# Transformer layer on eight cores: the output's last token tiles finished one by one, the last heads turned on TensorE, and DMA pieces at the start

**Trace summary.** How to read it: one execution, slowest core, us unless ns; L and a number is a source line. 1 busy time by engine, 2 the same in 40 slices (tenths; PEclk the granted TensorE clock), 3 DMA queues, 4 the chain that set the end, 5 groups by cost and what they waited for, 6 DMA issues and landing times.

```text
span 358.6 us, 7094 instructions; the slowest of 8 cores (355.1 to 358.6 us)
## 1 busy us (share of the span) xinstructions
PE 326.6 (91%) x2747; PEld 193.8 (54%) x2747; DVE 288.7 (81%) x640; ACT 230.7 (64%) x422; POOL 40.9 (11%) x61
## 2 busy tenths in 40 slices
PE   6398999999999999999999999999999699395995
PEld 2388885654454454434544454345455356295985
DVE  2969967999999999999999999975965934535673
ACT  6584435810568878888898888888655476431380
POOL 5000000000022112000100020011560112101000
PEclk9679999999999999999999999999999899978998
DMA  6959999996100000000001014002742000000101
GB/s 149 208 96 113 132 132 136 128 126 144 38 5 5 31 32 24 12 32 3 3 2 32 2 32 130 3 3 64 192 138 81 3 0 12 21 0 3 58 0 58
DMA packets 18097, 21.36 MB, mean 60 GB/s; under 512 B 5748, under 2 KB 11732, under 8 KB 17904
## 3 DMA queue, kind: packets, MB, share of 16 engines
q1 hardware_dynamic: 17992, 20.89, 29.9%
q10 hardware_dynamic: 72, 0.03, 0.0%
HBM read 10.44 MB, written 3.06 MB: 38 GB/s over the span
## 4 chain that ended last, share of the span: by engine, by line
PE 66%; DVE 18%; DMA 7%; issue 4%; ACT 2%; SPq 1%; POOL 0%; POOLq 0%; DVEq 0%; ACTq 0%
PE ps_acc L1584 21%; PE ps_s L1557 16%; PE ps_m L1541 9%; DVE sums_masked L1332 5%; DMA qs<-q_marks_scr 4%; PE ps_acc L1862 2%; DMA x<-in_x 2%; PE ps_acc L405 2%; PE ps_s L231 1%; PE ps_s L232 1%; PE ps_s L233 1%; DVE maxes L1325 1%; PE ps_m L1616 1%; PE ps_s L1511 1%; PE ps_m L1613 1%
## 5 line engine op out<-in xcount | busy, mean ns | idle before, releaser
L1249 ACT ACTIVATE probs<-ps_s 128x512 f32<-128x512 f32 x288 | 155.8, 596 | 49.8 <-PE ps_s L1557 46.0
L1325 DVE TENSOR_REDUCE maxes<-ps_m 128x2 f32<-128x1024 f32 x80 | 96.7, 1220 | 4.0 <-PE ps_m L1541 3.5
L1584 PE MATMUL ps_acc<-probs,vs 128*32 128x256 f32 (+1 forms) x1280 | 92.1, 370 | 1.3 <-ACT acc_sb L1284 0.9
L1557 PE MATMUL ps_s<-qs,ks 58*128 58x512 f32 (+3 forms) x384 | 75.8, 413 | 0.0
L1332 DVE CUSTOM_DVE_ANT_0 sums_masked<-ps_m,window 128x512 f32<-128x512 f32 (+1 forms) x128 | 73.3, 620 | 2.2 <-PE ps_m L1541 0.4
L1541 PE MATMUL ps_m<-ks,qs 56*128 56x512 f32 (+3 forms) x416 | 65.0, 354 | 2.9 <-DVE maxes L1332 1.2
L1557 PEld LDWEIGHTS ps_s<-qs,ks 58*128 58x128 f32 x384 | 35.7, 185 | 52.3 <-ACT probs L1249 45.2
L1584 PEld LDWEIGHTS ps_acc<-probs,vs 128*32 128x32 f32 x1280 | 26.8, 108 | 37.8 <-issue 23.5
L1215 POOL TENSOR_SCALAR_AFFINE_SELECT probs<-probs 128x512 f32<-128x512 f32 x32 | 19.9, 635 | 234.8 <-ACT probs L1249 234.8
L1541 PEld LDWEIGHTS ps_m<-ks,qs 56*128 56x128 f32 x416 | 36.9, 186 | 15.8 <-DVE maxes L1332 6.3
L405 PE MATMUL ps_acc<-w_o 128*128 128x512 f32 x52 | 20.7, 461 | 0.0
(11 more groups left out here) (149 smaller groups left out, 414.2 us busy)
## 6 DMA issues: line engine op xcount, KB each, us to landing
ks<-parts SPq DMA_DIRECT2D x36, 128.0 KB, 13.6
qs<-parts SPq DMA_DIRECT2D x18, 128.0 KB, 10.3
x<-in_x SPq DMA_DIRECT2D x4, 512.0 KB, 9.8
o_scr<-acc_sb SPq DMA_DIRECT2D x7, 256.0 KB, 2.3
ks<-k_marks_scr SPq DMA_DIRECT2D x4, 320.0 KB
latent<-in_L_ffn_w_fc SPq DMA_DIRECT2D x1, 1024.0 KB, 5.4
mx<-in_x SPq DMA_DIRECT2D x2, 512.0 KB, 8.2
latent<-in_L_ffn_w_proj SPq DMA_DIRECT2D x1, 1024.0 KB, 4.7
```

Of the source, the lines that this page charges most:

```text
L1249: act.activation(probs[:, s % RING, bank], ps_s[:, use % BANKS], ACT.Exp).then_inc(ring_taken, 1)
L1325: last = dve.tensor_reduce(most[:, :, p, t, spot], ps_m[:, 2 * slot:2 * slot + 2], AX.X, ALU.max)
L1557: last = pe.matmul(ps_s[:, place, col:col + width], stacks.k[rows, stacks.at(u, p), j * P:(j + 1) * P], stacks.q[c][rows, stacks.at(u, p), ...
L1584: last = pe.matmul(ps_acc[h * VW:(h + 1) * VW, q0 + a - col:q0 + b - col], vs[:, j, GH * u + h], probs[:, s % RING, h, a:b], start=(s in T ...
```

**Old kernel.**

| what | us |
| --- | --- |
| median of 3 runs | 361.59 (360.04 to 361.98) |
| the profiled execution: time, span of its slowest core (7) | 360.31, 358.6 |
| spans of the eight cores | 355.1 to 358.6 |
| TensorE, VectorE, ScalarE, GpSimd busy, of the span | 91%, 81%, 64%, 11% |
| mean granted TensorE clock of a core | 0.961 to 0.965 |
| first QKV product, first score product, last value product end | 16.50, 55.15, 299.1 |
| idle of TensorE before its first score product that the last query markers ended | 0.9 |
| idle of TensorE after 299.1: before the projection, before the second norm's transposes | 5.7, 4.0 |

**Computes.**

```python
# x: (4, 2048, 256), 16 heads of 16; hidden width 1024; all float32
def attn(x):                                  # x is layer-normed
    q, k, v = split(x @ W_attn + b_attn)      # per head
    s = (q @ k.T) / 4, causal; p = softmax(s)
    return concat_heads(p @ v) @ W_proj + b_proj

def bitlinear(x, w):                          # ternary weights with a row scale
    scale = clip(mean(|w|, axis=1), 1e-5)
    return x @ (clip(round(w / scale), -1, 1) * scale).T

def ffn(x):                                   # x is layer-normed
    h = bitlinear(x, w_fc) + gate * (x @ v.T @ fast_b.T @ u.T)
    return bitlinear(relu(h) ** 2, w_proj)

x = x + attn(layernorm(x))
x = x + ffn(layernorm(x))
```

**Modification.**

- Start: the first 512 tokens are loaded as four tiles, and the QKV weights as two pieces (query and key columns, value columns). The low parts of the query and key weights are formed on GpSimd and no longer on VectorE, and the value part is waited for only by the value products.
- Before attention: the first score product no longer waits for the second chunk's query markers. Twelve more stack parts (the second half for head groups 2 and 3) are turned on TensorE instead of loaded by 18 DMAs, in place of some of the idle-filling products; one ScalarE copy takes both halves of a bank. The markers of these stacks are loaded once the copies are done.
- End of attention: the last task's outputs and sums are transposed on TensorE, inverted and multiplied on VectorE and turned back on TensorE; the DMAs to and from DRAM for it are gone. The other heads of that chunk are scaled and split earlier. GpSimd squares three of the eight hidden tiles, and ScalarE squares none for this.
- End: the last two token tiles are accumulated one after the other in two banks, and each is scaled, added and stored singly.
- The second weight's tiles are formed in another order, and the first residual and norm stand a few steps later.

```diff
...
-TURNS = (1 + SHARERS) * GH
+TURNS_FIRST, TURNS = (1 + SHARERS) * GH, NCH * (1 + SHARERS) * GH
...
+W2_ORDER = (2, 3, 0, 1)
...
-    "load_second": 2 * TASK_END[-2] + 11, "scale_second": 2 * NS + 1, "split_second": 2 * NS + 2,
+    "load_proj": LATE + 9, "proj_bounds": LATE + 16, "proj_ternary": LATE + 16,
+    **{("form_w2", n): LATE + 20 + n for n in range(KH // 2)}, "turn_scales": LATE + 24,
+    "load_second": 2 * TASK_END[-2] + 11, "scale_second": 2 * NS - 5, "split_second": 2 * NS + 1,
...
-    **{("project", n): LATE + 15 + n for n in range(2)}, "vary_first": LATE + 16, "norm_first": LATE + 17,
+    **{("project", n): LATE + 15 + n for n in range(2)}, "vary_first": LATE + 18, "norm_first": LATE + 21,
...
-TURNED = [(load, y) for load in LOADS[3:6] for y in range(GH)]
+TURNED = [(load, y) for load in LOADS[3:6] + LOADS[9:12] for y in range(GH)]
...
-DVE_SQUARES = 6
-INVERTED, LOWERED, RESIDUAL = 1, 5, 7
-SPLIT, PROJECTED = 4, (5, 6)
+DVE_SQUARES, POOL_SQUARES = (0, 2, 4, 6, 7), (1, 3, 5)
+FINISHED = ((slice(0, 2), slice(2, 4)), (slice(0, 2), slice(2, 3), slice(3, 4)))
+INVERTED, LOWERED, RESIDUAL = 3, 5, 7
+TURNED_LAST, TURNED_BACK = 1, 3
+SPLIT, PROJECTED = 3, (5, 6)
...
+            for t in range(TT):
+                sp.dma_start(x[0][:, t], x_dram[0][:, t]).then_inc(tile_in[t], 16)
+            for loaded, cols in ((w_qk_loaded, slice(0, 2 * DIM)), (w_v_loaded, slice(2 * DIM, 3 * DIM))):
+                sp.dma_start(w_qkv_in[:, :, cols], io["W_attn"].rearrange("(k p) n -> p k n", p=P)[:, :, cols]).then_inc(loaded, 16)
...
-            load_q_marks(sp, scr, sh.early, 1, sh.early_marks)
+            load_q_marks(sp, scr, sh.early, 1, sh.second_marks)
...
+            pool.wait_ge(w_qk_loaded, 16)
+            pool.tensor_scalar(w_qkv_in[:, :, 0:DIM], w_qkv_in[:, :, 0:DIM], SCALE, None, ALU.mult).then_inc(q_scaled, 1)
+            pool.wait_ge(q_scaled, 1)
+            for part, tiles in ((1, range(KD, 2 * KD)), (2, range(KD))):
+                pool.wait_ge(weights_high, part)
+                for m in tiles:
+                    cols = slice(m * P, (m + 1) * P)
+                    last = pool.tensor_tensor(by_row(w_qkv[:, 1, :, cols]), by_pair(w_qkv_in[:, :, cols]),
+                                              by_row(w_qkv[:, 0, :, cols]).bitcast(F32), ALU.subtract)
+            last.then_inc(qk_split, 1)
...
             dve.wait_ge(b_qk_in, 16 * 2 * KD)
             dve.tensor_scalar(keep["b_qk"][:, 0:KD], keep["b_qk"][:, 0:KD], SCALE, None, ALU.mult)
-            dve.wait_ge(weights_high, 1)
-            for m in range(KD):
-                for k in range(KD):
-                    cols = slice(m * P, (m + 1) * P)
-                    dve.scalar_tensor_tensor(by_row(w_qkv[:, 1, k, cols]), by_pair(w_qkv_in[:, k, cols]), SCALE,
-                                             by_row(w_qkv[:, 0, k, cols]).bitcast(F32), ALU.mult, ALU.subtract)
-            dve.wait_ge(weights_high, 2)
-            for m in range(KD, 2 * KD):
-                cols = slice(m * P, (m + 1) * P)
-                dve.tensor_tensor(by_row(w_qkv[:, 1, :, cols]), by_pair(w_qkv_in[:, :, cols]),
-                                  by_row(w_qkv[:, 0, :, cols]).bitcast(F32), ALU.subtract)
+            copy_low(dve, xn_t[0], ps_t, xt_copied, xt_split, 0)
+            dve.wait_ge(weights_high, 3)
             dve.tensor_tensor(w_qkv[:, 1, :, 2 * DIM:], w_qkv_in[:, :, 2 * DIM:], w_qkv[:, 0, :, 2 * DIM:].bitcast(F32),
-                              ALU.subtract).then_inc(weights_split, 1)
-            copy_low(dve, xn_t[0], ps_t, xt_copied, xt_split, 0)
...
-            act.wait_ge(w_qkv_loaded, 16)
-            for m in range(KD):
-                cols = slice(m * P, (m + 1) * P)
-                last = act.activation(by_row(w_qkv[:, 0, :, cols]), by_pair(w_qkv_in[:, :, cols]), ACT.Copy, scale=SCALE)
-            last.then_inc(weights_high, 1)
-            for m in range(KD, 2 * KD):
-                cols = slice(m * P, (m + 1) * P)
-                act.copy(by_row(w_qkv[:, 0, :, cols]), by_pair(w_qkv_in[:, :, cols]))
+            act.wait_ge(w_qk_loaded, 16)
+            for tiles in (range(KD, 2 * KD), range(KD)):
+                if 0 in tiles:
+                    act.wait_ge(q_scaled, 1)
+                for m in tiles:
+                    cols = slice(m * P, (m + 1) * P)
+                    last = act.copy(by_row(w_qkv[:, 0, :, cols]), by_pair(w_qkv_in[:, :, cols]))
+                last.then_inc(weights_high, 1)
+            copy_high(act, xn_t[0], ps_t, xt_ready, xt_copied, 0)
+            act.wait_ge(w_v_loaded, 16)
             act.copy(w_qkv[:, 0, :, 2 * DIM:], w_qkv_in[:, :, 2 * DIM:]).then_inc(weights_high, 1)
-            copy_high(act, xn_t[0], ps_t, xt_ready, xt_copied, 0)
...
-                    pe.wait_ge(weights_split, 1)
+                    pe.wait_ge(qk_split, 1)
...
+                if n == 0:
+                    pe.wait_ge(v_split, 1)
...
-            load_k_marks(sp, scr, sh.later, sh.late_marks)
+            load_stacks(sp, sh, LOADS[8])
             for c in range(NCH):
+                sp.wait_ge(ring_taken, turned_uses(c))
+                load_k_marks(sp, scr, sh.later, sh.late_marks, slice(OWN * c, OWN * (c + 1)))
                 load_q_marks(sp, scr, sh.later, c, sh.late_marks)
-            for load in LOADS[8:12]:
-                load_stacks(sp, sh, load)
...
-                for r in range(2):
-                    rows = slice(ROW * r, ROW * r + TERMS)
-                    dst = sh.later.q[c][rows, y] if what == "q" else sh.later.k[rows, y, c * CH:(c + 1) * CH]
-                    last = act.copy(dst, ps_s[rows, use % BANKS])
-                last.then_inc(ring_taken, 1)
+                rows = slice(0, ROW + TERMS)
+                dst = sh.later.q[c][rows, y] if what == "q" else sh.later.k[rows, y, c * CH:(c + 1) * CH]
+                act.copy(dst, ps_s[rows, use % BANKS]).then_inc(ring_taken, 1)
...
@@ -1474,9 +1475,10 @@
                     copy_low(dve, lead.o_t, lead.o_in[0], lead.o_copied, lead.o_split, 0)
                 elif x == "split_second":
                     copy_low(dve, lead.o_t, lead.o_in[1], lead.o_copied, lead.o_split, KD, [0])
-                elif what == "other" and x[0] == "project":
-                    residual(dve, lead, lead.x[0], lead.x1[0], 0, x[1])
+                    copy_low(dve, lead.o_t, lead.o_in[1], lead.o_copied, lead.o_split, KD + 1, [1], slice(0, ROW))
                 elif x == "vary_first":
+                    for i in range(2):
+                        residual(dve, lead, lead.x[0], lead.x1[0], 0, i)
                     lead.norm.variance(dve, 0)
...
-                        pe.wait_ge(ring_taken, RING_USES["turn", TURNS - 1] + 1)
-                    if k == TASKS.index((sh.later.units[0], 0)):
-                        pe.wait_ge(sh.late_marks, 16 * MARK_LOADS)
+                        pe.wait_ge(ring_taken, turned_uses(c))
+                    if (u, c) == (sh.early.units[0], 1):
+                        pe.wait_ge(sh.second_marks, 16 * SECOND_MARK_LOADS)
+                    if u == sh.later.units[0]:
+                        pe.wait_ge(sh.late_marks, 16 * LATE_MARK_LOADS * (c + 1))
...
-                        fill(pe, keep["w_o"], ps_acc[:], 1 if x < TURNS else ITEM_FILLS if x + 1 < OPENING else LAST_FILLS)
+                        fill(pe, keep["w_o"], ps_acc[:], x % 2 if x < TURNS else ITEM_FILLS if x + 1 < OPENING else LAST_FILLS)
...
+        def y_bank(n, tt):
+            return lead.ps_m[:, 0] if (n, tt) == (1, 3) else ps_y[tt // 2]
...
+                for i, tiles in enumerate(FINISHED[n]):
...
-                    sp.dma_start(y_dram[n][:, 2 * i:2 * i + 2], y[u][:, 2 * i:2 * i + 2]).then_inc(y_stored[u], 16)
-            sp.wait_ge(lead.acc_copied, 2 * len(TASKS))
-            last_acc = lead.acc_sb[(len(TASKS) - 1) % 2]
-            spread_last(sp, last_acc, last_sums, lead.last_spread)
-            load_last(sp, last_acc, o_in[1], lead.last_loaded)
-            sp.wait_ge(lead.last_inverted, 1)
-            store_last(sp, scr, last_recip, lead.last_stored)
-            sp.wait_ge(lead.last_stored, 16)
-            repeat_last(sp, scr, r_in[1], lead.last_loaded)
+                    sp.dma_start(y_dram[n][:, tiles], y[u][:, tiles]).then_inc(y_stored[u], 16)
...
-            pool.wait_ge(lead.last_loaded, 16 * (GH + 1))
-            scale_o(pool, o_in[1], r_in[1], o_loaded[1], SECOND_LOADS, o_scaled, [1])
-            norm.take_power(pool, 1)
+            for n in range(NCH):
+                for m in POOL_SQUARES:
+                    pool.wait_ge(relu_done, KH * n + m + 1)
+                    if n > 0:
+                        pool.wait_ge(low_done, KH * (n - 1) + m + 1)
+                    pool.tensor_tensor(square[:, m], relu[:, m], relu[:, m], ALU.mult).then_inc(pool_squared, 1)
+                if n == 0:
+                    norm.take_power(pool, 1)
...
+            def invert_last():
+                dve.wait_ge(lead.last_turned, 1)
```

(121 more changed lines are left out.)

39 lines of the change are left out of this document (19 added, 20 removed).

**After the run.** Slower: a run takes 2.1% more time than it did.

The changed kernel took 369.79 us (median of 5 runs, 368.21 to 383.51) against 361.63 us of the kernel before. The ratio is 1.021, with a 95% interval of 1.016 to 1.026. So the kernel is slower, by 1.6% to 2.6%, where 351.1 us had been forecast.

The account below looks back on a forecast made before the run. TensorE and VectorE were taken to bound the long middle, one chain the seams, where the change acts. Gains of 8.2 + 2.0 + 0.9 = 11.1 us, with 0.6 us kept back for collisions, gave 351.1 us, range 347.5 to 355.0.

Parts of the forecast that it names:

- The opening gains 2.0 us: Opening: VectorE's low weight parts leave the chain (1.8 us) and a marker wait goes; of 2.7 us, 2.0 counted.
- The wait for the last query markers: Opening: this wait held TensorE's first score product for 0.9 us and falls away; part of the opening's 2.7 us.
- The seam: Behind attention: 5.7 us idle TensorE, 3.0 low clock and 0.5 squares saved, less 1.0 for turns: 8.2 us.
- The tail gains 0.9 us: Kernel end: last scale and add on half the columns save about 0.7 us, the half-size last store perhaps 0.2.
- The rest moves little: Long middle, bound by TensorE and VectorE: hardly touched; turned stacks add no TensorE time, removed loads were off the chain.
- The way to the slow side: Opening: markers issued after the turns hold it some 10 us, GpSimd's work slows VectorE: about 363.5 us; chance slower 0.03.

**Why the prediction was wrong.**

**The main cause.** The changed kernel is slower because its rebuilt start (weights and first tokens loaded in pieces, low weight parts on GpSimd) issues the DMAs that feed attention later, while TensorE is ready for them 1.0 us earlier in the mean. TensorE then waits, and after the wait it runs at 1.2 GHz, for 27 and 51 us on the two cores concerned. In the profiled execution two of eight cores waited 2.4 and 4.1 us for the first key stacks, and ended at 358.7 and 368.3 us where the six others, which had waited 0.8 us at most, ended at 344.5 to 347.0 us. Three runs show it from three sides. With 12 more filling products (products whose result nobody uses) in that gap and nothing else changed, the kernel took 353.0 us (the kernel before 364.7 us beside it, ratio 0.967). With only the start put back it took 351.5 us (before 364.3 us, 0.967). And the kernel before, given an idle time of 4.8 us at that place, lost its clock on all eight cores and took 378.9 us (before 364.7 us, 1.037).

The Trainium skill, "TensorE: Matmul & The Clock Gate", section "HAM oscillation — how this bites in real kernels", says that a DMA wait between groups of products can put TensorE's clock back to its half rate. The trace agrees: the granted clock is 0.50 after the wait of 4.1 us and 1.00 on the cores that had waited 0.8 us or less.

**Where the prediction failed.** Step by step:

- *The opening gains 2.0 us, since VectorE's low weight parts leave the chain.* This is the step that failed. It priced only what ends earlier. TensorE was through the query, key and value products 1.0 us earlier in the mean of the cores (its filling products began at 50.0 us instead of 51.0). But ScalarE made the key markers 0.8 us later (14.2 instead of 13.4 us): its weight copies now waited for GpSimd, and the markers themselves for a small GpSimd op behind the new weight work. The markers' trip to DRAM took longer too, so their load, with all stacks behind it in the queue, was issued at 21.2 us instead of 19.7 in the mean of the cores. The consumer moved forward and the producer back, in a stretch with the DMA share at 1.0. The first score product came at 53.0 us in the mean both before and after, so nothing of the 2.0 us arrived, and the two cores with the longest waits lost their clock. No term asked for the landing of the loads, and none priced a clock that falls.
- *The wait for the last query markers, 0.9 us, falls away.* It did, but in the trace of the kernel before only core 7 had it, and the key stacks landed no earlier: core 3 had its first score product at 52.0 us before and at 55.8 us after. With the start put back, that core's first product came at 51.9 us without a wait.
- *The seam, from the last attention product to the second layer of chunk 0, gains 8.2 us: 5.7 of waiting, 3.0 of low clock, 0.5 of squares, less 1.0 for turning the last heads on TensorE.* The mechanism was right and the size wrong. From ScalarE's last copy of attention's sums to the second layer core 7 took 22.4 us before and 18.5 after, 3.9 us less. Waiting and low clock went as said, 8.7 us. But the turns take 1.7 us (0.60 and 1.09, the second set in eight products), and two new waits stand there, 1.3 us for VectorE's scaled heads and 1.4 us for their low half. VectorE inverts the sums at 296.8 us, 3.3 us after they are turned, as the inversion stands behind two squares and two low parts in its order. Free time in VectorE's average was no proof of free time at that moment. From the second layer to the second norm's transposes it is 8.0 us in both, so the squares gave nothing, and the stretch behind is 1.1 us longer.
- *The tail gains 0.9 us.* Right: from the last product to the end it took 4.1 us before and 3.2 after on core 7.
- *The rest moves little.* Missed, to the good: the last attention task became 6.1 us shorter on core 4 and 4.9 us on core 7. Before, VectorE's residuals waited for the projection in front of the second weight's ternary form. TensorE then stood for 3.6 us at that weight, and on core 4 had a mean clock of 0.62 over 8 us. After the change neither is there. Which of the moved steps did it was not tried one by one.
- *The way to the slow side: late markers stall the opening, 363.5 us.* It named late markers, but those of the later stacks, which no core waited for. The stall came from the early key stacks behind the early markers. It was 4.1 us at most, and core 3 ended 22 us after the undisturbed cores, so the clock cost more than the stall.

The forecast of 351.1 us lies near what the undisturbed cores alone would give, about 349 us (an estimate: 347.0 us for the slowest of them and 1.7 us between span and time, as in the profiled execution). That is partly luck: the seam was too large by 4 us, and the last task was missing with 5 to 6. The measured time is set by a cost that the sum did not have. With only the last task, seam and tail changed the kernel took 352.1 us (ratio 0.963), against 0.967 for the whole change with more filling products and for the change without its start, so the opening's rebuild brought no gain that could be seen even where it did no harm.

**What stays open.** Why a spell at half clock lasts 3 us on one core and 31 or 51 us on another was not settled. With VectorE holding TensorE idle for 4.8 us in both, the changed kernel was at half clock for 32.4 us a core in the mean with its own fills and for 17.5 us with the more numerous fills of before. So the fills bear on the length, but they don't fix it. It was also not tried to move the marker ops alone ahead of the weight work, and they explain only part of the delay: on core 3 the marker copy stood 1.4 us later than before and the load 2.0 us later. In the run with 12 more filling products, whose start is the same, the load was issued at 20.0 us in the mean and not at 21.2, so the time of the trip to DRAM varies between executions.

Single late cores are not wholly the change's own. In 6 of the 14 executions of the kernel before that were taken beside the experiments a core took 366 us or more (the time was then 368.7 to 385.2 us), and in one of 12 executions of the three variants near 352 us a core took 357.9 us. No trace shows what these cores waited for. The kernel after had such a core in 5 of 5 executions, and only one of these was profiled; that the wait for the stacks was the cause in the four others is likely but not shown.

**What to carry to other kernels.**

- Before speeding up a stage that feeds on DMAs issued by the same stage, write down both ends: when the consumer will be ready, and when the last load it needs lands. Here a consumer that gained 1.0 us against a load that lost 1.5 was worse than both left alone.
- A tiny op on an idle engine is not free to stand anywhere: here the marker copy on ScalarE waited for a GpSimd op of 0.24 us behind the weight work, and the whole load stream stood behind the markers. Put what starts a DMA queue first (a suggestion, not tried here).
- On eight cores the metric is the worst core. A wait of some microseconds that only two of eight cores meet still sets the time, and the row to read is each core's granted clock, not the page of one core.

**What the runs showed of the hardware.**

- After an idle time of 4.8 us TensorE ran at 1.2 GHz for 27.3 to 51.2 us on each of eight cores in the kernel after, and for 3.4 to 30.7 us in the kernel before. It did so while busy: core 3 of the changed kernel, after a wait of 4.1 us, stayed at 0.50 in stretches in which TensorE was busy 10.00 of 10.00 us. In the last attention task and behind attention core 4 of the kernel before lost its clock three times, each time with a wait of 3.6 to 5.7 us, and was at half clock for 6.8 us each time.
- A wait of 2.4 us was followed by 27.3 us at half clock (core 1 of the changed kernel), while waits of 0.4 and 0.8 us on two other cores were followed by none.
- VectorE and ScalarE fall back with it: in the half-clock stretch of core 3 they were busy 5.9 and 2.3 of 10 us, against 9.8 and 4.4 at full clock on core 7.
- A square of 128x512 elements took GpSimd 1.04 us and VectorE 0.69 us.
